# Windowed attention on one core: values computed as channels by tokens and transposed, bias products per head, rows distributed by DMA

## The diff under test

The values are computed as q and k are: the weights are loaded and the tokens stream (tasks t0, t1), ScalarE copies the result to `vst`, and TensorE transposes it chunk by chunk (x0 to x3) into the banks from which VectorE copies `v` as before. The bias products are made per head with a 32 x 32 weight each, in place of one 128 x 128 weight for the four heads. The row part of the bias, which TensorE added into the bank of the column part by identity products in two pieces (`hrow`, `hrow_lo`), is added by VectorE while it evacuates the column part. ScalarE and VectorE write q, k and the bias of four heads at once to `qst`, `kst` and `wst`, and SyncE's DMAs spread them to the heads' places in `qaug` and `kaug`; the scores wait for these DMAs. The loads of `xin` and the stores and loads of `xr` are issued in the order of the slots from the same queue. The places of the tasks beside the units are others.

```diff
-FIRST_BANK = [2, 3, 4, 5, 6, 7, 0, 1, 2, 3, 4, 5, 0]
-TASKS = ["q0", "q1", "q2", "k0", "h0", "h1", "k1", "v0", "w0", "w1", "v1", "v2", "v3"]
+FIRST_BANK = [2, 3, 4, 5, 6, 7, 0, 1, 2, 3, 4, 5, 6, 7, 0]
+TASKS = ["q0", "q1", "q2", "k0", "h0", "h1", "k1", "t0", "w0", "w1", "t1", "x0", "x1", "x2", "x3"]
...
+place("aggregate", 1, 0, [5])
+place("transpose", 1, 0, [9, 10, 12, 12, 14, 15, 16, 20, 22, 23])
+place("project", 0, 1, [0, 1, 2, 2, 3, 3, 3, 4, 5, 5, 6, 7, 7, 7, 8])
+place("project", 0, 2, [8, 9, 10, 11, 13, 14, 15, 16, 16, 16, 18, 19, 20, 21, 21])
+place("project", 1, 0, [24, 24, 25, 25, 28, 29, 29, 29, 29, 29, 30, 31, 31, 32, 32])
+place("out", -1, 0, [13, 17, 17, 19, 22, 26, 27, 29])
+place("spread", 1, 0, [0, 0, 0, 0, 3, 3, 3, 4, 4, 4])
+place("normalise", 1, 0, [8, 8, 8, 9, 9, 9, 10, 11, 12, 12])
+INVERSE_AT = 6
...
-        relw = sb("relw", [P, 2, WS, GH, HD])
+        relw = sb("relw", [P, 2, WS, HD])
...
-        qaug = sb("qaug", [P, NG, 2, TOK])
+        qaug = sb("qaug", [P, 2, 2, TOK])
...
-        hrow, hrow_lo = (ctx.enter_context(nc.sbuf_tensor(n, [P, TOK], F32R)) for n in ("hrow", "hrow_lo"))
-        unit = ctx.enter_context(nc.sbuf_tensor("unit", [P, P], F32R))
+        hrow = sb("hrow", [P, TOK])
+        qst, kst, wst, vst = (sb(n, [P, TOK]) for n in ("qst", "kst", "wst", "vst"))
...
+            def distribute(i, g, n):
+
+                group = i * NG + g
+                if TASKS[n] == "q2":
+                    sp.wait_ge(q_ready, (group + 1) * 3)
+                    for head in range(GH):
+                        rows, at = slice(head * HD, (head + 1) * HD), 64 * (head % 2)
+                        sp.dma_start(qaug[at:at + HD, group % 2, head // 2, :], qst[rows, :]).then_inc(q_placed, 16)
+                elif TASKS[n] == "k1":
+                    sp.wait_ge(k0_ready, group + 1)
+                    sp.wait_ge(k1_ready, group + 1)
+                    for head in range(GH):
+                        rows, at = slice(head * HD, (head + 1) * HD), 64 * (head % 2)
+                        to = kaug[at:at + HD, g, head // 2, :, :]
+                        sp.dma_start(to[:, 0:FULL * FULL, :], kst[rows, 0:NF].rearrange("p (x k) -> p x k", k=KEYS))\
+                            .then_inc(k_placed, 16)
+                        edge = NF + 4 * SMALL
+                        sp.dma_start(to[:, FULL * FULL:NWIN - 1, 0:SMALL],
+                                     kst[rows, NF:edge].rearrange("p (x k) -> p x k", k=SMALL)).then_inc(k_placed, 16)
+                        sp.dma_start(to[:, NWIN - 1, 0:EDGE * EDGE], kst[rows, edge:TOK]).then_inc(k_placed, 16)
+                elif TASKS[n] == "w1":
+                    sp.wait_ge(columns_ready, (group + 1) * 2)
+                    for head in range(GH):
+                        rows, at = slice(head * HD, (head + 1) * HD), 64 * (head % 2) + HD
+                        sp.dma_start(qaug[at:at + HD, group % 2, head // 2, :], wst[rows, :]).then_inc(w_placed, 16)
...
+                if kind == "t":
+                    nc.scalar.activation(vst[:, h * HALF:(h + 1) * HALF], ps[:, bank, :], ACT.Identity).then_inc(vt_ready, 1)
                     return
...
-                    for head in range(GH):
-                        rows = slice(head * HD, (head + 1) * HD)
-                        at = 64 * (head % 2)
-                        flat = kaug[at:at + HD, g, head // 2, :, :].rearrange("p x k -> p (x k)")
-                        last = nc.scalar.activation(flat[:, 0:HALF], ps[rows, bank, :], ACT.Identity,
-                                                    bias=kb[rows, g:g + 1], scale=SCALE)
-                    last.then_inc(k0_ready, 1)
+                    if group:
+                        act.wait_ge(k_placed, group * N_KEYS_PLACED)
+                    nc.scalar.activation(kst[:, 0:HALF], ps[:, bank, :], ACT.Identity, bias=kb[:, g:g + 1],
+                                         scale=SCALE).then_inc(k0_ready, 1)
                     return
...
-                for head in range(GH):
-                    rows = slice(head * HD, (head + 1) * HD)
-                    at = 64 * (head % 2)
-                    last = nc.scalar.activation(qaug[at:at + HD, g, head // 2, first:first + size], src[rows, :],
-                                                ACT.Identity, bias=qkb[rows, g:g + 1])
-                last.then_inc(q_ready, 1)
+                if group and h == 0:
+                    act.wait_ge(q_placed, group * N_PLACED)
+                nc.scalar.activation(qst[:, first:first + size], src, ACT.Identity, bias=qkb[:, g:g + 1]).then_inc(q_ready, 1)
...
-                if kind == "h":
-                    dve.wait_ge(rows_ready, (i * NG + g) * 2 + h + 1)
-                    low, high = (t.rearrange("p (c r) -> p r c", r=W) for t in (hrow_lo, hrow))
-                    src = ps[:, bank, 0:SET_ROWS[h] * W].rearrange("p (s c) -> p s c", c=W)
-                    for (dst, part), (rounded, _) in zip(places_in_set(low, src, h), places_in_set(high, src, h)):
-                        last = nc.vector.tensor_tensor(dst, part, rounded.bitcast(F32), ALU.subtract)
-                    last.then_inc(rows_low, 1)
-                    return
...
-                    for head in range(GH):
-                        rows = slice(head * HD, (head + 1) * HD)
-                        at = 64 * (head % 2)
-                        to = kaug[at:at + HD, g, head // 2, :, :]
-                        flat = to.rearrange("p x k -> p (x k)")
-                        rest = NF - HALF
-                        places = [(flat[:, HALF:NF], ps[rows, bank, 0:rest]),
-                                  (to[:, FULL * FULL:NWIN - 1, 0:SMALL],
-                                   ps[rows, bank, rest:rest + 4 * SMALL].rearrange("p (x k) -> p x k", x=4)),
-                                  (to[:, NWIN - 1, 0:EDGE * EDGE], ps[rows, bank, rest + 4 * SMALL:HALF])]
-                        for dst, src in places:
-                            last = nc.vector.tensor_scalar(dst, src, qkb[rows, NG + g:NG + g + 1], SCALE, ALU.add, ALU.mult)
-                    last.then_inc(k1_ready, 1)
+                    if group:
+                        dve.wait_ge(k_placed, group * N_KEYS_PLACED)
+                    nc.vector.tensor_scalar(kst[:, HALF:TOK], ps[:, bank, :], qkb[:, NG + g:NG + g + 1], SCALE,
+                                            ALU.add, ALU.mult).then_inc(k1_ready, 1)
...
-                    for head in range(GH // 2, GH):
-                        rows = slice(head * HD, (head + 1) * HD)
-                        at = 64 * (head % 2) + HD
-                        for dst, src in columns_in_set(qaug[at:at + HD, g, head // 2, :],
-                                                       ps[rows, bank, 0:SET_ROWS[h] * W], h):
-                            last = nc.vector.tensor_copy(dst, src)
-                    last.then_inc(columns_dve, 1)
+                    if h == 0:
+                        dve.wait_ge(rows_ready, (group + 1) * 2)
+                        if group:
+                            dve.wait_ge(w_placed, group * N_PLACED)
+                    for dst, src, row in columns_in_set(wst, ps[:, bank, 0:SET_ROWS[h] * W], hrow, h):
+                        last = nc.vector.tensor_tensor(dst, src, row, ALU.add)
+                    last.then_inc(columns_ready, 1)
...
-                    if kind == "w":
-
-                        pe.wait_ge(rows_low, (i * NG + g + 1) * 2)
-                        for t in (hrow, hrow_lo):
-                            pairs = places_in_set(t.rearrange("p (c r) -> p c r", r=W), dst, h)
-                            for n, (src, part) in enumerate(pairs):
-                                nc.tensor.matmul(part, unit[:, :], src, start=(n == 0 and t is hrow), stop=False,
-                                                 skip_group_check=True)
...
-                        last = nc.tensor.matmul(dst[:, m:m + (nr - 1) * places + 1:places, :],
-                                                relw[:, 0 if kind == "h" else 1, at + m, :, :].rearrange("p j c -> p (j c)"),
-                                                src, start=(kind == "h"), stop=True, skip_group_check=True)
-                elif kind == "v":
+                        for head in range(GH):
+                            own = slice(head * HD, (head + 1) * HD)
+                            last = nc.tensor.matmul(dst[own, m:m + (nr - 1) * places + 1:places, :],
+                                                    relw[own, 0 if kind == "h" else 1, at + m, :], src[own],
+                                                    start=True, stop=True, skip_group_check=True)
+                elif kind == "x":
                     lo, hi = VGROUPS[h]
+                    pe.wait_ge(vt_ready, (i * NG + g) * 2 + (1 if h == 0 else 2))
                     for n, (_, at, _, nr, _, ncol) in enumerate(CHUNKS[lo:hi]):
-                        for c in range(CC):
```

(161 more changed lines are left out.)

8 lines of the change are left out of this document (1 added, 7 removed).

## What the kernel has to compute

```python
B, H, W, D = 8, 32, 32, 384; HEADS, WS, HD = 12, 14, 32
xn  = layer_norm(x) * w + b
win = pad_to_42x42(xn), cut into 3 x 3 windows of 14 x 14
q, k, v = split(win @ qkv_w + qkv_b)                # 12 heads of 32
attn = einsum("bqc,bkc->bqk", q * HD**-0.5, k)
rel_h = einsum("bhwc,hkc->bhwk", q, rel_pos_h[coords])
rel_w = einsum("bhwc,wkc->bhwk", q, rel_pos_w[coords])
attn = softmax(attn + rel_h[..., :, None] + rel_w[..., None, :])
x = x + unpad(attn @ v) @ proj_w + proj_b
x = x + gelu(layer_norm(x) @ fc1_w + fc1_b) @ fc2_w + fc2_b
# second layer: 2-D Hartley transform, block-diagonal products, inverse, residual
```

## Baseline

| | |
|---|---|
| time, median of 3 runs | 2918.73 us (2913.17 to 2920.82) |
| profiled execution, its time | 2918.96 us |
| its span | 2917.2 us |
| TensorE (PE) busy | 2734.5 us (94%), 20252 matmuls |
| weight loads (PEld) busy | 2115.7 us (73%) |
| VectorE (DVE), ScalarE (ACT), GpSimd (POOL) busy | 1443.8, 1453.5, 693.6 us |
| mean granted TensorE clock | 0.972 of full speed |

### One profiled run, no edit

The page is one execution under the profiler, slowest core; times in us unless marked ns, Lnnn a source line. Parts: engine busy times, 40 slices in busy tenths (PEclk is TensorE's granted clock), DMA queues, the critical chain, the costliest instruction groups (busy, mean ns, idle before and its releaser), DMA issues. The chain is left out here.

```text
span 2917.2 us, 54356 instructions
## 1 busy us (share of the span) xinstructions
PE 2734.5 (94%) x20252; PEld 2115.7 (73%) x20252; DVE 1443.8 (49%) x3231; ACT 1453.5 (50%) x4267; POOL 693.6 (24%) x668
## 2 busy tenths in 40 slices
PE   4999999999999999999959999999999979999996
PEld 3667676676777777776638888888888866766663
DVE  3667656676676666665743333333333333333335
ACT  3675666656666666656434344343343323444440
POOL 1233333333323333333421111111211210111110
PEclk8999999999999999999979999999999989999998
DMA  5000010100101010010031111111111124563337
GB/s 141 1 23 1 2 66 1 45 23 16 52 1 45 23 45 23 2 45 1 24 134 36 46 49 35 46 49 35 49 46 35 52 73 142 142 157 89 90 91 283
DMA packets 100410, 164.71 MB, mean 56 GB/s; under 512 B 16084, under 2 KB 93780, under 8 KB 98884
## 3 DMA queue, kind: packets, MB, share of 16 engines
q1 hardware_dynamic: 78760, 132.62, 15.5%
q10 hardware_dynamic: 21472, 29.67, 2.9%
HBM read 98.55 MB, written 63.70 MB: 56 GB/s over the span
## 5 line engine op out<-in xcount | busy, mean ns | idle before, releaser
L413 ACT ACTIVATE prob<-ps,nmax 98x196 f32<-98x196 f32 (+2 forms) x1056 | 433.7, 424 | 446.4 <-DVE nmax L503 445.0
L384 POOL TENSOR_TENSOR prob<-prob,rinv 98x784 f32<-98x784 f32 (+2 forms) x264 | 394.3, 1494 | 953.8 <-DVE rinv L509 953.5
L702 PE MATMUL ps<-xT,wqkv 128*128 128x392 f32 (+2 forms) x720 | 290.3, 547 | 12.8 <-ACT xT L424 10.1
L1063 ACT ACTIVATE p_hid<-psp,p_fc1b 128x512 f32<-128x512 f32 x192 | 132.6, 690 | 337.4 <-PE psp L1158 218.1
L503 DVE TENSOR_REDUCE nmax<-ps 98x4 f32<-98x784 f32 (+2 forms) x264 | 254.9, 966 | 87.3 <-PE ps L769 75.9
L1156 PE MATMUL psp<-p_w_hi,p_hid_hi 128*128 128x384 f32 x768 | 266.5, 347 | 0.0
L1157 PE MATMUL psp<-p_w_lo,p_hid_hi 128*128 128x384 f32 x768 | 258.9, 337 | 0.0
L1158 PE MATMUL psp<-p_w_hi,p_hid_lo 128*128 128x384 f32 x768 | 258.8, 337 | 0.0
L769 PE MATMUL ps<-kaug,qaug 64*98 64x196 f32 (+2 forms) x2496 | 237.7, 342 | 19.0 <-DVE attnT L540 12.2
L1131 DVE TENSOR_TENSOR p_hid_lo<-p_hid,p_hid_hi 128x512 fp32r<-128x512 f32 x192 | 132.8, 692 | 237.9 <-ACT p_hid_hi L1067 237.9
L1156 PE MATMUL psp<-p_xn_hi,p_w_hi 128*128 128x512 f32 x576 | 231.3, 401 | 5.9 <-DVE p_xn_lo L1096 5.9
(11 more groups left out here) (150 smaller groups left out, 4869.6 us busy)
## 6 DMA issues: line engine op xcount, KB each, us to landing
ztm<-z SPq DMA_DIRECT2D x68, 192.0 KB, 3.6
y<-yo ACTq DMA_DIRECT2D x17, 768.0 KB, 3.4
xr<-in_x SPq DMA_DIRECT2D x16, 768.0 KB, 4.6
x<-xr SPq DMA_DIRECT2D x16, 768.0 KB, 3.6
p_xt<-x SPq DMA_DIRECT2D x64, 192.0 KB, 3.0
x<-p_xt SPq DMA_DIRECT2D x64, 192.0 KB, 2.3
z<-p_zt SPq DMA_DIRECT2D x64, 192.0 KB, 1.9
xres<-x SPq DMA_DIRECT2D x8, 1536.0 KB, 13.5
```

Of the source, the lines that this page charges most:

```text
L384: nc.gpsimd.tensor_tensor(pr, pr, rinv[0:nq, q % 3, :].unsqueeze(2).to_broadcast([nq, GH, KEYS]), ALU.mult).then_inc(prob_ready, 1)
L413: last = nc.scalar.activation(prob[0:nq, q % 3, head, :], ps[0:nq, 2 * (q % 2) + head % 2, (head // 2) * KEYS:(head // 2 + 1) * KEYS], ACT ...
L702: last = nc.tensor.matmul(ps[:, bank, 0:size], wqkv[:, c, base:base + P], xT[:, parity, c, first:first + size], start=(c == 0), stop=(c == ...
```

## Measured

The kernel now needs 4.2% less time.

The kernel after takes 2794.07 us (median of 4 runs, 2792.72 to 2797.74), the kernel before 2915.95 us beside it; the ratio is 0.9582, with a 95% interval of 0.9564 to 0.9601. That is 122 us less. Its profiled execution has a span of 2791.4 us.

What follows compares the result with a forecast made beforehand. The prediction took TensorE to bound the attention and summed savings of 41, 36 and 13 us to about 90 us. It put the likeliest case a little short of that, at 2835 us, range 2785 to 2900.

Steps and rivals of the forecast that it cites:

- TensorE's saving: In the attention: less TensorE time for values, identity products and bias products, 41, 36 and 13 us, about 90 us.
- 41 us for the values: Values on TensorE: from 225.0 us to 138 us of streamed products plus 46 us of transposes, saving 41 us.
- 36 for the identity products: Row part of the bias: the identity products that leave TensorE save 36 us.
- 13 for the bias products: Bias products per head: 5376 records for 1344, counted at 165 us against 178 us, saving 13 us.
- the relief: ScalarE and VectorE lose work they are not bound by; this can take some microseconds from TensorE's idle time.
- The rival: Bias products of 32 rows don't overlap: 57 ns a record, 306 us, kernel about 2970 us; chance of slower 0.12.
- The DMAs' price: Scores wait for DMAs 1 to 2 us once an image, some 10 us in all, about cancelling the relief.

## Review

### Why the time fell by more than was predicted

The forecast was 2835 us, with a range of 2785 to 2900. The kernel after took 2794 us, 122 less than before where some 90 had been summed. From the first score product to the end of the last output projection, by runs (TensorE's busy time, idle time, and mean granted clock of that stretch):

| kernel | time | busy | idle | clock |
|---|---|---|---|---|
| before | 2916 us | 1355.4 | 43.7 | 0.98 |
| before, per-head bias products alone | 2920 | 1340.3 | 65.5 | 0.98 |
| before, q and k spread by DMA alone | 2871 | 1330.3 | 27.7 | 1.00 |
| after | 2794 | 1237.6 | 44.7 | 0.99 |
| after, values made directly | 2832 | 1282.1 | 37.8 | 0.99 |
| after, row part added by TensorE | 2855 | 1274.3 | 64.8 | 0.99 |
| after, q and k written by the engines | 2908 | 1275.0 | 124.2 | 0.96 |
| the same, tasks at the old places | 2863 | 1276.6 | 78.9 | 0.97 |

**The main cause.** The 122 us come from two things: TensorE, which bounds the attention, has less to do (118 us less of busy time in the stage, part of it from the clock), and ScalarE and VectorE hand it banks and operands sooner. Spreading q and k by DMA, done alone in the kernel before, took 45 us off (2916 to 2871). The rest of the change took another 77 us off that (2871 to 2794), with 92.7 us less of TensorE's busy time at nearly the same clock and 17 us more of idle time. Without the DMAs of q and k the rest of the change is worth far less: 11 us at the places of the new kernel (2908 us beside 2919 for the kernel before) and 53 us at the old ones (2863 us beside 2916). So 45 and 53 us alone make 98 of the 122; the last 24 came only with both in one kernel, and how much of these the new places make was not tried.

**TensorE's saving came out as summed, but one term by its own row did not.** The prediction summed 41 us for the values, 36 for the identity products and 13 for the bias products, some 90 us. From the kernel before with q and k spread by DMA alone to the kernel after, TensorE's busy time fell by 92.7 us. Making the values directly again gave back 44.5 us of busy time and 38 us of time. Putting the identity products back gave 36.7 us of busy time. If these shares simply add, 92.7 - 44.5 - 36.7 = 11.5 us is left for the bias products. Their own row, from which the 13 us were priced, fell by more: from 178.4 to 139.7 us in the whole execution, 26 ns a record where 31 had been counted (165 us over 5376 records). The per-head bias products alone, in the kernel before, show why this is not the gain of the engine: their row fell by 29.8 us in the stage (169.1 to 139.3) and TensorE's busy time by 15.1. The rows of the other lines rose by 5.5 us, and the time that the lines share fell by 9 us: added up, the lines come to 93 us more than the busy time before and to 84 us more in that run. So the term of 13 us is mis-sized by its own measure (38.6 us), and that it fits what TensorE gained is in part luck.

**The step that failed** is the relief, the work taken off ScalarE and VectorE. The prediction said that ScalarE and VectorE lose work that they are not bound by, that this takes some microseconds from TensorE's idle time, and that the waits for the DMAs about cancel it. Alone, in the kernel before, the spreading of q and k by DMA was worth 45 us. In its profiled execution TensorE's idle time in the stage fell by 16 us, the busy time of the same instructions by 25, at a clock of 1.00 for 0.98, and the first scores came 7 us earlier. In the kernel before, ScalarE wrote each piece of q head by head: 32 partitions of 392 elements took 575 ns and there were four of them, while one write of 128 partitions of 392 took 586 ns in the kernel after. In seven images, each time near the end of the first of the three groups of heads, the transposes of the next image's input waited 1.3 us for these writes. TensorE's waits of this kind in the stage (in total, times, the longest), in the kernel before and then with q and k spread by DMA:

```profile
PE ps L658 <- ACT qaug L467: 9.5, 8, 1.3
```

```profile
PE ps L678 <- ACT qst L498: 0.3, 1, 0.3
```

The idle time itself was small, but behind each wait of 1.3 us TensorE's granted clock fell to its lower level for some microseconds. The prediction read idle time as the whole price of a wait; the stretches at the lower clock took some 26 us of the stage, by an estimate from the granted clock in stretches of 5 us, and 3 us where q and k went by DMA. About 17 of the 26 us lie right behind these seven waits.

**The rows of the bias show the same.** Adding the row part on TensorE again costs 61 us of time for 36.7 us of busy time. Beside the products it brings back VectorE's second piece, and TensorE waits 29.9 us for that; its idle time rose by 20 us in all. The other way round, per-head bias products alone in the kernel before gained nothing (2920 us; ratio 1.0001, 0.9991 to 1.001): busy time fell by 15 us and waits rose by 22. The Trainium skill, TensorEngine Tiling (Array Packing), section PSUM Bottleneck, says that tiling speeds up TensorE but not the evacuation of PSUM, so that the copy may become the bottleneck. This run agrees, with 15 us of busy time saved and 22 us more waited, 17 of them for VectorE's subtraction that empties a bank of the row products.

**The rival did not come about.** The slower case supposed that products of 32 rows would not overlap and cost 57 ns a record. They cost 26 ns (134.0 us over 5152 in the stage).

**The DMAs' price was right.** The prediction had TensorE wait 1 to 2 us for the DMAs once an image, 10 us in all. In the kernel after, TensorE's timeline and SyncE's DMA issues where an image ends:

```profile
380.61 2.84 PE L710 MATMUL ps<-xT,wqkv 128*128 128x512 f32 x6
384.81 0.91 PE L776 MATMUL ps<-kaug,qaug 64*98 64x196 f32 x8 [1.36 <-issue]
```

```profile
379.68 0.60 SPq L350 DMA_DIRECT2D kaug<-kst  x1
380.32 2.50 SPq L355 DMA_DIRECT2D qaug<-wst  x4
382.86 0.59 SPq L359 DMA_DIRECT2D x<-xr  x1
```

The scores wait 1.36 us for the column part's DMAs (the wait is put down to "issue", since no instruction ended it), and the seven waits of this kind at the ends of images come to 10.0 us, 0.8 to 2.8 us each; the first scores of all wait another 2.4 us. The column part was ready at 377.6 us; its four DMAs had to follow twelve for the keys in SyncE's queue, at about 0.6 us each.

**What stays open.** The run with q and k spread by DMA alone also took over the order in which SyncE loads and stores and the two-fold buffer of q; their share was not tried by itself, and why the first scores came 7 us earlier was not followed up. The column part's way through VectorE and DMAs was tried only together with the rest. The places of the tasks were tried only together with the engines' writes, where they made 45 us.

### What to carry to other kernels

Where one engine is busy for 97% of a stage, its work can still not be priced alone: ask which evacuation each shortened piece will run into, and whether that engine's queue has room. A wait of 1.3 us on TensorE was followed here by a stretch at the lower clock that took another 2 to 3 us, so look at the granted clock behind each wait and not only at the idle time. Writes that are split by partitions, four of 32 where one of 128 would do, took four times as long on ScalarE here (575 ns for each of the four, 586 ns for the one), and DMAs can do the spreading, if the waits for them, some 10 us here, stay below what they save.

### What the hardware showed that was not expected

The bias products of rows and of columns have the same shapes and counts, but TensorE reads the streamed operand in steps of one element for the rows and of 32 elements (128 bytes) for the columns. TensorE's busy time (count) in the kernel after for the 112 records of the rows, then for the 112 of the columns:

```profile
93.77:95.75 1.98, 1.98 (x112) 1.00 0.16 35
105.77:109.49 3.72, 3.71 (x112) 1.00 0.30 65
```

That is 18 and 33 ns a record. With the whole 128 x 128 weights of the kernel before, the 28 records of the rows took 3.33 us and the 28 of the columns 1.97 + 1.97 = 3.94 us, so nearly all that the small weights save is saved in the rows. No run changed the step alone, so that it is the cause is argued, not shown. The Trainium skill, SBUF — State Buffer, section Door 1: The DMA port swizzle, says that each SBUF access that crosses to a new 16-byte line pays a penalty, which fits the direction of these two numbers.
